# A pre-norm attention layer with a ternary linear: the linear in exact float32r products, two pairs of score banks in the passes that run alone, and the rope products of two batches on GpSimd

**Profile.** The page is one execution under the profiler, slowest core; times in us unless marked ns, Lnnn a source line. Parts: engine busy times, 40 slices in busy tenths (PEclk is TensorE's granted clock), DMA queues, the critical chain, the costliest instruction groups (busy, mean ns, idle before and its releaser), DMA issues.

```text
span 219.2 us, 4794 instructions
## 1 busy us (share of the span) xinstructions
PE 185.5 (85%) x1850; PEld 144.1 (66%) x1850; DVE 148.1 (68%) x327; ACT 108.5 (49%) x205; POOL 120.2 (55%) x208
## 2 busy tenths in 40 slices
PE   6297757697698887999898999999899999959953
PEld 1176656576566866798678877886776776737632
DVE  1768978879967699879778977987657751222401
ACT  3445203330655647465838365565757668462130
POOL 1663462532963357853866487479739469291130
PEclk9999995758769999999999999999999999996978
DMA  6999966877001913810096039115910010100101
GB/s 220 347 317 199 216 118 148 139 172 122 4 3 45 226 25 96 174 26 4 6 235 103 5 113 207 22 47 124 179 55 3 0 57 0 51 0 0 48 0 48
DMA packets 20422, 21.41 MB, mean 98 GB/s; under 512 B 1584, under 2 KB 19120, under 8 KB 20400
## 3 DMA queue, kind: packets, MB, share of 16 engines
q1 hardware_dynamic: 20112, 20.32, 41.4%
q10 hardware_dynamic: 288, 0.79, 1.1%
HBM read 4.59 MB, written 2.10 MB: 31 GB/s over the span
## 4 chain that ended last, share of the span: by engine, by line
PE 54%; DVE 13%; POOL 12%; DMA 7%; issue 7%; ACT 5%; SPq 2%; POOLq 0%; ACTq 0%
PE c_ps L1212 11%; PE a_ps L1106 7%; PE pv_ps L1193 7%; PE scoret_ps L1169 6%; PE score_ps L1144 5%; DVE neg_max L843 5%; DMA qk_rows<-parts 4%; PE a_ps L1118 4%; PE score_ps L1138 4%; POOL probs L393 4%; PE c_ps L1052 2%; PE a_ps L1203 2%; POOL roped L256 2%; ACT probs L564 2%; DVE rope_s L824 2%
## 5 line engine op out<-in xcount | busy, mean ns | idle before, releaser
L843 DVE TENSOR_REDUCE neg_max<-score_ps 128x2 f32<-128x512 f32 (+1 forms) x96 | 61.5, 682 | 16.0 <-PE score_ps L1144 15.3
L564 ACT ACTIVATE probs<-scoret_ps 128x512 f32<-128x512 f32 x96 | 52.1, 596 | 27.7 <-PE scoret_ps L1169 27.3
L393 POOL TENSOR_SCALAR_AFFINE_SELECT probs<-probs 128x256 f32<-128x256 f32 (+1 forms) x96 | 46.4, 502 | 32.8 <-ACT probs L564 31.4
L256 POOL TENSOR_TENSOR roped<-rope_c,rope_s 128x512 f32<-128x512 f32 x15 | 19.3, 1303 | 28.1 <-DVE rope_s L824 28.1
L1169 PE MATMUL scoret_ps<-qk_rows 64*128 64x256 f32 (+1 forms) x256 | 26.0, 304 | 2.6 <-ACT probs L564 1.8
L1193 PE MATMUL pv_ps<-probs,v 128*32 128x128 f32 (+1 forms) x512 | 25.5, 336 | 2.9 <-POOL probs L393 2.7
L1144 PE MATMUL score_ps<-qk_rows 62*128 62x128 f32 (+1 forms) x256 | 27.7, 317 | 0.0
L1169 PEld LDWEIGHTS scoret_ps<-qk_rows 64*128 64x128 f32 x256 | 18.9, 194 | 7.9 <-ACT probs L564 3.9
L1106 PE MATMUL a_ps<-xn_h,wqk_h 128*128 128x256 f32 x64 | 20.3, 317 | 2.8 <-DVE xn_l L872 2.8
L1138 PE MATMUL score_ps<-tri_bf,ident_bf 64*128 64x128 bf16 (+1 forms) x96 | 16.4, 252 | 7.1 <-DVE neg_max L843 4.3
L1193 PEld LDWEIGHTS pv_ps<-probs,v 128*32 128x32 f32 x512 | 14.6, 111 | 11.5 <-POOL probs L393 4.0
(11 more groups left out here) (91 smaller groups left out, 355.8 us busy)
## 6 DMA issues: line engine op xcount, KB each, us to landing
qk_rows<-parts SPq DMA_DIRECT2D x48, 256.0 KB, 5.1
xs<-in_x SPq DMA_DIRECT2D x8, 256.0 KB, 6.4
out_y<-xs SPq DMA_DIRECT2D x8, 256.0 KB, 2.3
qk_rows<-spare_r SPq DMA_DIRECT2D x6, 256.0 KB, 8.1
wqkv<-in_w_qkv ACTq DMA_DIRECT2D x2, 384.0 KB, 4.0
spare<-in_rows SPq DMA_DIRECT2D x1, 512.0 KB, 6.4
const<-in_consts SPq DMA_DIRECT2D x1, 256.0 KB, 4.7
wo<-in_w_o SPq DMA_DIRECT2D x1, 256.0 KB, 6.2
```

What stands on the lines that cost most here:

```text
L256: eng.tensor_tensor(roped[:, s], rope_c[:, s], rope_s[:, s], ALU.add if s else ALU.subtract).then_inc(rope_made[s], 1)
L393: nc.gpsimd.affine_select(out=blk, in_=blk, compare_op=ALU.is_ge, fill=0.0, base=0, pattern=[[0, blk.shape[1]], [1, P]], channel_multiplie ...
L564: nc.scalar.activation(probs[n // 6][:, n % 6, :], scoret_ps[n % 2][:], ACT.Exp, scale=HD ** -0.5).then_inc(exp_done, 1)
L843: nc.vector.tensor_reduce(neg_max[a % 2][:, t, r, pairs.start:pairs.stop], score_ps[r][:].rearrange("p (h k) -> p h k", k=keys), AX.X, ALU ...
```

**Starting point.**

- time, median of three runs: 221.94 us (220.05 to 224.84)
- the profiled execution: 221.26 us, span 219.2 us
- PE busy: 185.5 us, 85%
- PEld busy: 144.1 us, 66%
- DVE busy: 148.1 us, 68%
- POOL busy: 120.2 us, 55%
- ACT busy: 108.5 us, 49%
- chain that ended last: PE 54%, DVE 13%, POOL 12%, DMA 7%, issue 7%, ACT 5%

**Computes.**

```python
def attn(x, w_qkv, b_qkv, w_o, b_o):
    qkv = (x @ w_qkv + b_qkv).reshape(B, S, H, 3 * hd).transpose(0, 2, 1, 3)
    q, k, v = jnp.split(qkv, 3, axis=-1)
    q = q * cos + rotate_half(q) * sin
    k = k * cos + rotate_half(k) * sin
    logits = jnp.einsum('bhqd,bhkd->bhqk', q, k) / math.sqrt(hd)
    logits = jnp.where(causal, logits, jnp.float32(-9000000000000000.0))
    score = jax.nn.softmax(logits, axis=-1)
    a = jnp.einsum('bhqk,bhkd->bhqd', score, v)
    return a.transpose(0, 2, 1, 3).reshape(B, S, D) @ w_o + b_o

def ffn(x, weight, bias):
    scale = jnp.mean(jnp.abs(weight))
    w_t = jnp.clip(jnp.round(weight / (scale + EPS)), -1.0, 1.0)
    w_ste = weight + stop_gradient(w_t * scale - weight)
    return jnp.einsum('bsi,oi->bso', x, w_ste) + bias

x = x + attn(layernorm(x), ...)
x = x + ffn(layernorm(x), ...)
```

**Patch.** Five things change. (1) The ternary weights are kept as -1, 0 and 1 in float32r; the input of the linear is split into a high part (ScalarE) and a low part (VectorE), the linear is two float32r products instead of one float32 product, and the scale is multiplied in at the output. (2) Batch 0's pass one and batch 7's pass two alternate between both bank pairs, and their waits allow one fill more in flight. (3) The rope products of batches 1 and 2 leave VectorE: ScalarE copies q and k with the bias out of the banks, and GpSimd multiplies. (4) The ternary weights and the low part of the value weights are made on GpSimd. (5) 26 matmuls on zeros (`keep_busy`) are added in the first stages, and the lists of all engines are put in a new order.

```diff
-        wf_t = sb("wf_t", [P, C, D])
+        wf_t = sb("wf_t", [P, C, D], F32R)
...
-        xn2_t = sb("xn2_t", [P, C, S])
+        xn2_h = sb("xn2_h", [P, C, S], F32R)
+        xn2_l = sb("xn2_l", [P, C, S], F32R)
...
+        def max_banks(a, m):
+            return scoret_ps if a == 0 and m % 2 else score_ps
+        def exp_banks(b, m):
+            return score_ps if b == B - 1 and m % 2 else scoret_ps
...
+        SPREAD = (1, 2)
+        def products_made(z):
+            return (rope_mul_p, 2 * SPREAD.index(z) + 2) if z in SPREAD else (rope_mul, 2 * (z + 1 - sum(q < z for q in SPREAD)))
...
-            wait(eng, rope_mul, 2 * z + 2)
+            wait(eng, *products_made(z))
...
+            def ternary_weights():
+                pool.wait_ge(wf_step, 3)
+                nc.gpsimd.tensor_scalar(wf_up[:], wf[:], wf_scale[:, 1:2], None, ALU.is_gt)
+                nc.gpsimd.tensor_scalar(wf_down[:], wf[:], wf_scale[:, 2:3], None, ALU.is_lt).then_inc(wf_step, 1)
+                pool.wait_ge(wf_step, 4)
+                nc.gpsimd.tensor_tensor(wf_up[:], wf_up[:], wf_down[:], ALU.subtract).then_inc(wf_ready, 1)
+            def low_value_weights():
+                pool.wait_ge(wvh_made, 1)
+                nc.gpsimd.tensor_tensor(wv_l[:], wqkv[:, :, QK:], wv_h[:].bitcast(F32),
+                                        ALU.subtract).then_inc(wvl_made, 1)
+            def spread_products(z, s):
+                at = 2 * SPREAD.index(z) + s + 1
+                wait(pool, qk_copied, at)
+                pool.wait_ge(tables_in, 16)
+                nc.gpsimd.tensor_tensor(rope_s[:, 1 - s], rope_c[:, s], spread(sin, 1, 2), ALU.mult).then_inc(sines_made, 1)
+                wait(pool, sines_made, at)
+                nc.gpsimd.tensor_tensor(rope_c[:, s], rope_c[:, s], spread(cos, 1, 2), ALU.mult).then_inc(rope_mul_p, 1)
...
+            low_value_weights()
             deviation(1)
...
             rope_sum(0, pool, 0)
+            add_bias(0)
+            ternary_weights()
+            deviation(3)
+            spread_products(1, 0)
+            spread_products(1, 1)
+            rope_sum(1, pool, 0)
             rope_sum(1, pool, 1)
-            rope_sum(1, pool, 0)
-            add_bias(0)
-            deviation(3)
             low_parts(1, pool, 0)
+            spread_products(2, 0)
+            spread_products(2, 1)
             rope_sum(2, pool, 1)
             rope_sum(2, pool, 0)
             deviation(4)
             low_parts(2, pool, 0)
-            rope_sum(3, pool, 1)
             rope_sum(3, pool, 0)
             deviation(5)
-            low_parts(3, pool, 0)
+            rope_sum(3, pool, 1)
...
+            def qk_copy(z, s):
+                wait(act, qk_ps, 2 * z + s + 1)
+                if s == 0:
+                    act.wait_ge(qk_bias_in, 16)
+                    wait(act, rope_made[0], z)
+                    wait(act, rope_made[1], z)
+                for w in range(2):
+                    last = nc.scalar.activation(rope_c[:, s, w], qk_banks[s][:, w * S:(w + 1) * S], ACT.Identity,
+                                                bias=qk_bias[:, 2 * s + w:2 * s + w + 1])
+                last.then_inc(qk_copied, 1)
...
-                    nc.scalar.activation(probs[n // 6][:, n % 6, :], scoret_ps[n % 2][:], ACT.Exp,
+                    nc.scalar.activation(probs[n // 6][:, n % 6, :], exp_banks(b, m)[n % 2][:], ACT.Exp,
...
-                nc.scalar.copy(xn2_t[:].rearrange("p c s -> p (c s)"), c_ps[:]).then_inc(xn2t_made, 1)
+                wait(act, ffn_ps, d)
+                nc.scalar.copy(xn2_h[:].rearrange("p c s -> p (c s)"), c_ps[:]).then_inc(xn2h_made, 1)
...
-                dve.wait_ge(wf_step, 3)
-                nc.vector.tensor_scalar(wf_up[:], wf[:], wf_scale[:, 1:2], wf_scale[:, 0:1], ALU.is_gt, ALU.mult)
-                nc.vector.tensor_scalar(wf_down[:], wf[:], wf_scale[:, 2:3], wf_scale[:, 0:1], ALU.is_lt,
-                                        ALU.mult).then_inc(wf_step, 1)
-                dve.wait_ge(wf_step, 4)
-                nc.vector.tensor_tensor(wf_up[:], wf_up[:], wf_down[:], ALU.subtract).then_inc(wf_step, 1)
-                dve.wait_ge(wf_step, 5)
-                nc.vector.tensor_tensor(wf_down[:], wf_up[:], wf[:], ALU.subtract).then_inc(wf_step, 1)
-                dve.wait_ge(wf_step, 6)
-                nc.vector.tensor_tensor(wf_up[:], wf[:], wf_down[:], ALU.add).then_inc(wf_ready, 1)
...
-                                            score_ps[r][:].rearrange("p (h k) -> p h k", k=keys),
+                                            max_banks(a, m)[r][:].rearrange("p (h k) -> p h k", k=keys),
...
-                nc.vector.tensor_tensor(xs[:, d].rearrange("p t d -> p (t d)"), c_ps[:],
-                                        x2_bias[:].rearrange("p t d -> p (t d)"), ALU.add).then_inc(y_made, 1)
+                nc.vector.scalar_tensor_tensor(xs[:, d].rearrange("p t d -> p (t d)"), c_ps[:], wf_scale[:, 0:1],
+                                               x2_bias[:].rearrange("p t d -> p (t d)"), ALU.mult, ALU.add).then_inc(y_made, 1)
+            def xn2_low(d):
+                wait(dve, xn2h_made, d + 1)
+                wait(dve, ffn_ps, d)
+                nc.vector.tensor_tensor(xn2_l[:].rearrange("p c s -> p (c s)"), c_ps[:],
+                                        xn2_h[:].rearrange("p c s -> p (c s)").bitcast(F32), ALU.subtract).then_inc(xn2l_made, 1)
...
+            def keep_busy(count):
+                for _ in range(count):
+                    mm(scoret_ps[0][:], zeros_bf[:, 0:P], zeros_bf[:], start=True, stop=True)
...
-                wait(pe, max_done, FILLS * a + n)
+                banks = max_banks(a, m)
+                wait(pe, max_done, FILLS * a + n - (2 if a == 0 or n == 0 and a == 1 else 0))
...
-                wait(pe, exp_done, FILLS * b + n)
+                banks = exp_banks(b, m)
+                wait(pe, exp_done, FILLS * b + n - (2 if b == B - 1 and n else 0))
...
-                wait(pe, xn2t_made, d + 1)
-                linear(xn2_t, wf_t, ffn_ps)
+                wait(pe, xn2h_made, d + 1)
+                wait(pe, xn2l_made, d + 1)
+                for t in range(T):
+                    cols, toks = slice(t * D, (t + 1) * D), slice(t * P, (t + 1) * P)
+                    for c in range(C):
+                        for xpart in (xn2_h, xn2_l):
+                            last = mm(c_ps[:, cols], xpart[:, c, toks], wf_t[:, c, :], start=c == 0 and xpart is xn2_h,
+                                      stop=c == C - 1 and xpart is xn2_l)
+                last.then_inc(ffn_ps, 1)
...
             busy_start(8)
             xn_transpose(0)
             busy_start(4)
+            keep_busy(5)
             qk_project(0, 0)
             qk_project(0, 1, xnl_made, 1)
             value_bias()
             v_project(0, rope_mul, 1)
             xn_transpose(1, rope_mul, 2)
+            ternary_scale()
+            keep_busy(15)
             qk_project(1, 0, v_made, 1)
+            ternary_transpose()
             qk_project(1, 1, xnl_made, 2)
-            v_project(1, rope_mul, 3)
-            xn_transpose(2, rope_mul, 4)
-            ternary_scale()
+            v_project(1, qk_copied, 1)
+            xn_transpose(2, qk_copied, 2)
+            keep_busy(6)
+            scores(0, 0)
+            scores(0, 1)
             qk_project(2, 0, v_made, 2)
+            scores(0, 2)
+            scores(0, 3)
             qk_project(2, 1, xnl_made, 3)
-            scores(0, 0)
-            ternary_transpose()
-            scores(0, 1)
-            v_project(2, rope_mul, 5)
-            scores(0, 2)
-            xn_transpose(3, rope_mul, 6)
-            scores(0, 3)
             scores(0, 4)
-            qk_project(3, 0, v_made, 3)
             scores(0, 5)
+            xn_transpose(3, qk_copied, 4)
+            v_project(2, qk_copied, 3)
+            maxima_transpose(0, v_made, 3)
+            qk_project(3, 0, maxt_made, 1)
             qk_project(3, 1, xnl_made, 4)
             scores(1, 0)
-            maxima_transpose(0, rope_mul, 7)
-            xn_transpose(4, rope_mul, 8)
+            scores_t(0, 0)
+            xn_transpose(4, rope_mul, 4)
+            scores_t(0, 1)
...
             o_transpose(6, attn_made, 11)
             scores_t(7, 2)
+            scores_t(7, 3)
             ternary_linear(5)
             attn_transpose(6)
-            scores_t(7, 3)
+            scores_t(7, 4)
+            scores_t(7, 5)
             attn_project(6)
-            scores_t(7, 4)
             values(7, 0)
             values(7, 1)
-            scores_t(7, 5)
             values(7, 2)
             values(7, 3)
-            xn2_transpose(6)
             o_transpose(7, attn_made, 13)
             busy_end(4)
-            ternary_linear(6)
+            xn2_transpose(6)
             attn_transpose(7)
             busy_end(2)
+            ternary_linear(6)
             attn_project(7)
             busy_end(12)
             xn2_transpose(7)
```

(141 more changed lines are left out.)

303 lines of the change are left out of this document (145 added, 158 removed).

**Forecast.** TensorE was taken to bound 90 to 180 us, and TensorE and VectorE taking turns on one bank pair the start. 4.8 + 0.3 + 5 + 1 = 11 us off 221.9 gives 211 us, range 204 to 218.5.

**Outcome.** Faster: a run takes 1.2% less time than it did.

The changed kernel takes 217.94 us (median of 20 runs, 215.22 to 220.95) against 220.89 us before (20 runs); ratio 0.9878, 95% interval 0.9843 to 0.9912. It is faster by 1.2%, about 3 us, where 11 us were forecast. Ratios compare undisturbed executions alone, medians take all of them, and the profiled execution of the changed kernel is one of its longer ones (220.1 us). TensorE's granted clock was lower in it between 30 and 68 us than in three other profiles whose lists are the same up to batch 2's maxima (the changed kernel with the float32 linear put back, with batch 7's second pair undone, and without the subtraction): 0.59 against 0.90 to 0.93 from 60 to 68 us, where they differ most. Times of the start are therefore compared with the kernel before by these three.

What follows compares the result with a forecast made beforehand.

Steps and rivals of the forecast that it cites:

- 5 us at the start: From 33 to 57 us: second bank pair and rope off VectorE could save 8 us, of which 5 are counted.
- 4.8 in the middle: TensorE nearly full, 90 to 180 us: ternary linear 0.96 us instead of 1.92, for about five batches, 4.8 us.
- 1.3 at the end: Closing chain: linear less subtraction nets about 0.3 us; batch 7's second bank pair saves perhaps 1 us.
- The first half: Start: batch 0's twelve reductions, 8.2 us, run nearly back to back; the 24 us shrink to about 16.
- the 5 us kept: Start: 5 of 8 us counted, as GpSimd gets four 1.3 us products per batch and the clock may drop.
- The forecast mechanism: Start: second bank pair ends turn-taking of TensorE and VectorE; eight rope instructions each for batches 1 and 2 leave VectorE.
- GpSimd's load and the clock: Start: rope products beside ternary weights on GpSimd, and a clock that need not stay up, reduce 8 us to 5.
- the silent one: Middle: only the linear's 4.8 us is counted there; no term for the new lists' order.
- room for the subtraction of 0.7 us: Middle: VectorE, busy 8.3 us in 10, has room for a subtraction of about 0.69 us per batch.
- priced the pair at 1 us: End: batch 7's second bank pair in pass two saves perhaps 1 us.
- The way that was feared: Start: GpSimd delivers batches 1 and 2 late, giving about 227 us; chance of slower 0.07.
- The strongest way to end slower: Start: GpSimd's some 16 us delays first causal masks, TensorE idles, clock near 0.69 until 75 us; about 227 us.

**Why the change gave 3 us where 11 were forecast.**

The direction was right and the size was not. The forecast had three terms: 5 us at the start (up to batch 2's maxima), 4.8 in the middle (from there to batch 7's maxima), 1.3 at the end. The cuts are ScalarE's copies of a batch's maxima, which end the first of its two passes over the scores. The start took 85.9 us before and 86.4 to 86.8 in three profiles with the changed kernel's lists up to there (89.2 in its own profile, at a lower granted clock); the middle took 91.4 us before and 91.8 after, the end 41.9 and 37.4. So nothing was gained in the first two, and the 3 us that were gained come out of the end. The main causes: at the start the DMA queue sends a small transfer behind large ones, and 2.8 us came back when that was undone; in the middle the new lists took back the 3.3 us that the new linear saves there.

**The start: the largest cause of the missing gain that a run shows is one line of the DMA list.** The forecast was that a second pair of score banks, and rope products taken off VectorE, shorten the 24 us from batch 0's rows to the first exponential to 16, and that 5 of the 8 us are kept. The first half came close: these 23.5 us (33.0 to 56.5; the 57 of the forecast is where the second exponential starts) became 17.0 to 17.7 in the three profiles, and batch 0's maxima came at 44.1 to 44.5 us instead of 52.4. The step that failed is the 5 us kept. The forecast mechanism did not give the time alone: batch 3's two projections, which took 5.3 us on the way to these maxima before, stand behind them now, so that a part of it had to be paid back. With batch 0's second pair undone its maxima came at 47.7 us, with the rope products back on VectorE at 48.0.

What a run won back had been lost to the order of the DMA queue. Its new list sends batch 3's rows ahead of batch 1's maxima. In the profile of the changed kernel the maxima were ready at 69.8 us; six transfers of rows had been issued from 65.9 to 70.2 us, and the small one behind them took 5.0 us to land. TensorE stood idle for 3.2 us, and from 76 to 80 us its granted clock was 0.60 on average where it was 1.00 before; the three other profiles have the same wait, and 0.50 in the first 4 us behind it. With that one line put ahead of the rows the kernel took 214.11 us, ratio to the kernel before 0.9749 against the changed kernel's 0.9878: 2.8 us less by the ratios, 3.8 by the medians. Batch 2's maxima then came at 82.5 us, 3.4 ahead of the kernel before, which is most of the 5 us. The forecast named GpSimd's load and the clock as what might eat the gain, and not the order of the DMA queue.

The Trainium skill, page "DMA: Bandwidth & Descriptors", section "Queues, rings and completion order", says that each DMA engine takes the descriptors of a ring in their order; the trace agrees, with 5.0 us for this transfer behind the rows against 2.3 us for batch 0's in the kernel before. The Trainium skill, page "TensorE: Matmul & The Clock Gate", section "Why this matters for your kernels", warns that an idle gap between matmuls can drop TensorE back to its lower clock; the trace agrees, with 0.60 behind the gap and 1.00 without it.

**The middle: the linear's saving was sized nearly right, and the new lists spend it.** The forecast was 0.96 us less for each of five batches. One new linear takes 1.14 us and not 0.96, so it saves 0.78 us. With the float32 linear put back in the changed kernel the middle takes 95.1 us instead of 91.8 and the kernel 222.89 us, so in these lists the linear is worth 3.3 us of the 4.8. The step that failed is the silent one, that the rest of the change leaves the middle as it was: the new lists without the new linear take 3.7 us more there than the old ones (95.1 against 91.4). About 1.2 us of that is work that stands in this stretch only in the new lists: one v projection (1.43) and three score fills (0.8 and twice 0.43) more, one output projection (1.92) less. The traces show where the rest lies. TensorE is busy 90.8 us there against 88.6 before, of which the 1.2 us are a part, and idle 4.3 us against 2.8. In the changed kernel it is busy 87.4 us and idle 4.4: its work fell by 1.2 us where 4.8 were forecast, and its waits grew by 1.6. Longer than before are the waits for VectorE, 1.2 us for row maxima instead of 0.3 and 1.3 us for rope products instead of none. Which places in the lists make these waits was not tested. It is not VectorE's new subtraction: without it the middle is 91.8 us all the same. Nor is it the idle matmuls, the rope products of batches 1 and 2 or either bank pair, since the middle is 91.6 to 91.9 us without any one of them.

In the old lists the same linear is worth less than nothing: put alone into the kernel before, it took 222.56 us, ratio 1.0104, and the middle 92.3 us. There VectorE's maxima came later and TensorE waited 3.5 us for them in the middle instead of 1.0. The forecast held that VectorE, busy 8.3 us in 10, had room for the subtraction of 0.7 us; that was no proof that its next result can come 0.7 us later.

**The end: forecast 1.3 us, measured 4.5.** Of the 4.5 us, 1.9 is work that only changed sides of the cut: batch 7's v projection (1.43) and a score fill (0.43) stand ahead of batch 7's maxima in the new lists. Middle and end together fell from 133.3 to 129.2 us, 4.1 us where 6.1 were forecast. With batch 7's second pair undone in the new lists the end takes 41.9 us, so in the traces the pair is worth 4.5 us there; the whole kernel says 3.7 by the medians, but only 0.7 by the ratios (0.9912, interval 0.9851 to 0.9974). The forecast priced the pair at 1 us; in these lists without it TensorE had three waits for exponentials (2.6 us in all), and a linear among them ran at the lower clock, 2.00 us instead of 1.15. The kernel before shows no such wait from 182 us on, so this price belongs to the new lists. The linear itself gave nothing at the end: with it put back in float32 the end is 37.4 us too, because the subtraction on the closing chain costs what the matmuls save; without the subtraction it is 36.0.

**The way that was feared did not come about.** The strongest way to end slower was GpSimd, made late by the rope products of batches 1 and 2. GpSimd was 9.5 us in 10 busy from 20 to 50 us, yet with these products back on VectorE the kernel took 221.84 us (four runs), not less than with them on GpSimd. Putting batch 1's score fills ahead of batch 3's projections did not save the start's gain either: 221.28 us, ratio 1.0044.

What stays open: which places in the lists make the waits of the middle, and what batch 0's second pair is worth in all (224.0 us without it over ten runs, ratio 1.0017, interval 0.9893 to 1.0142; in its trace 3.3 us at batch 0's maxima and about 1 us at batch 2's).

**What to carry to other kernels.**

Where a change reorders the lists of several engines, read the DMA queue's list like any engine's: here a small transfer that releases TensorE stood behind large ones whose rows were first read 19 us after the last of them was issued (89.6 us against 70.2), and moving it was worth 1.3%. A saving of one engine's time has a price only together with a list: in the middle the same linear gave 3.3 us in one order and cost 0.9 in another, so cut the span at one event of each batch and compare the stretches before believing a busy share. Before comparing, list what work stands between two cuts in either order: here 5.3 us of projections at the start and 1.9 us of work at the end had only changed sides. A second buffer for a pass that runs alone paid most at the end here; at the start little of it is shown to have been kept.

**What the runs showed of the hardware.**

A wait of 3.2 us on TensorE can cost its stretch more than itself: behind it the granted clock averaged 0.50 to 0.60 for the next 4 us, and moving the transfer shortened the stretch from batch 1's to batch 2's maxima to 16.2 us, from 20.9 us in three profiles and 19.4 in a fourth. The whole kernel gained 2.8 us by the ratios and 3.8 by the medians. With the 26 idle matmuls the granted clock from 20 to 30 us was 0.88 to 1.00, without them 0.66, but no gain in time is shown for them: ratio 0.9922 without them, 0.9878 with them, and the intervals overlap.
